# A GLA, cross attention and mixture-of-experts decoder layer: output stage on PSUM banks 2 and 3, gate levels on banks 0 and 1, cross attention waiting per bank

**Profiler page.** The page is one execution under the profiler, slowest core; times in us unless marked ns, Lnnn a source line. Parts: engine busy times, 40 slices in busy tenths (PEclk is TensorE's granted clock), DMA queues, the critical chain, the costliest instruction groups (busy, mean ns, idle before and its releaser), DMA issues.

```text
span 1092.0 us, 19525 instructions
## 1 busy us (share of the span) xinstructions
PE 747.6 (68%) x7690; PEld 492.6 (45%) x7690; DVE 543.3 (50%) x1441; ACT 396.0 (36%) x844; POOL 278.8 (26%) x260
## 2 busy tenths in 40 slices
PE   0375785685686686687587587355589899999900
PEld 0154444444444445445345345223468566666600
DVE  3765545555555544554554533522665433333357
ACT  0546145235236226226225312334324344444300
POOL 3131211221121121031031011046437122222265
PEclk9986657656657656557656655555789999999955
DMA  5430000000000000000000000680012111111134
GB/s 195 159 126 2 1 2 1 1 2 1 1 2 1 1 2 1 1 2 2 1 2 1 1 2 1 207 311 5 1 39 103 44 59 58 58 58 58 51 109 134
DMA packets 39876, 49.27 MB, mean 45 GB/s; under 512 B 5649, under 2 KB 31983, under 8 KB 39788
## 3 DMA queue, kind: packets, MB, share of 16 engines
q1 hardware_dynamic: 34796, 37.51, 10.4%
q0 software_dynamic: 3072, 8.39, 2.5%
q10 hardware_dynamic: 1920, 2.13, 0.6%
HBM read 31.51 MB, written 16.52 MB: 44 GB/s over the span
## 4 chain that ended last, share of the span: by engine, by line
PE 58%; DVE 22%; ACT 11%; issue 4%; DMA 2%; POOL 2%; ACTq 0%; POOLq 0%; SPq 0%; DVEq 0%
PE psum L887 9%; PE psum L763 6%; PE psum L909 5%; PE psum L746 3%; ACT late L1122 3%; PE psum L766 3%; PE psum L785 3%; PE psum L774 3%; PE psum L779 3%; PE psum L734 2%; DVE late L1495 2%; PE psum L833 2%; PE psum L703 2%; PE psum L847 2%; POOL early L530 2%
## 5 line engine op out<-in xcount | busy, mean ns | idle before, releaser
L473 POOL TENSOR_TENSOR early<-early 128x256 f32<-128x256 f32 x56 | 47.3, 845 | 292.4 <-PE psum L668 250.1
L887 PE MATMUL psum<-early,late 128*128 x468 | 107.4, 379 | 0.7 <-issue 0.6
L520 POOL TENSOR_TENSOR late<-late 128x512 bf16<-128x512 f32 x39 | 42.5, 1090 | 145.4 <-ACT late L1202 145.4
L1402 DVE TENSOR_TENSOR early<-early 128x256 f32<-128x256 f32 x56 | 23.7, 424 | 106.5 <-PE psum L668 106.5
L763 PE MATMUL psum<-late 32*77 32x256 f32 x256 | 63.7, 646 | 17.8 <-ACT late L1122 17.4
L1122 ACT ACTIVATE late<-psum 77x512 f32<-77x512 f32 x64 | 34.5, 587 | 95.0 <-PE psum L766 95.0
L887 PEld LDWEIGHTS psum<-early,late 128*128 128x128 bf16 x468 | 45.8, 98 | 47.4 <-issue 1.1
L1682 DVE TENSOR_TENSOR late<-late,psum 128x512 f32<-128x512 f32 x39 | 26.9, 691 | 69.1 <-PE psum L887 66.0
L909 PE MATMUL psum<-early,late 128*128 x468 | 57.3, 273 | 0.0
L459 POOL TENSOR_TENSOR early<-x,early 128x512 f32<-128x512 f32 x40 | 51.2, 1302 | 6.7 <-DMA x<-in_x 6.7
L504 POOL TENSOR_TENSOR early<-early 128x1024 bf16<-128x1024 f32 x20 | 42.5, 2138 | 38.1 <-ACT early L1153 38.1
(11 more groups left out here) (279 smaller groups left out, 1731.0 us busy)
## 6 DMA issues: line engine op xcount, KB each, us to landing
x_slots<-zeros SPq DMA_DIRECT2D x1, 4992.0 KB, 20.9
late<-x_slots SPq DMA_DIRECT2D x39, 128.0 KB, 2.1
y_slots<-late SPq DMA_DIRECT2D x39, 128.0 KB, 1.7
early<-in_w1T SPq DMA_DIRECT2D x8, 512.0 KB, 10.6
early<-in_w3T SPq DMA_DIRECT2D x8, 512.0 KB, 10.3
early<-in_w2T SPq DMA_DIRECT2D x8, 512.0 KB, 10.5
x<-in_x SPq DMA_DIRECT2D x8, 256.0 KB, 10.0
out<-late SPq DMA_DIRECT2D x16, 128.0 KB, 2.6
```

The lines of the kernel that those rows point to most:

```text
L473: e.tensor_tensor(Kv[:, :, :, 0], Kv[:, :, :, 0], F_[:, :, :, 1:2].to_broadcast([P, DC, nb, h]), ALU.mult).then_inc(*lev_g.of(b, f"k{n}"))
L520: e.tensor_tensor(tl_r[k % 2], h_r[k % 2], th_r[k % 2], ALU.subtract).then_inc(*th_g.of(k, "lo"))
L887: mm = e.matmul(bank[:], xx[:, d, :], w_part(expert + 1, half, part, d * F, F), start=pi == 0 and d == 0, stop=pi == 2 and d == DC - 1)
```

**Timings so far.**

- time, median of 3 runs: 1092.33 us (1091.43 to 1093.49)
- the profiled execution's own time: 1093.83 us
- its span: 1092.0 us
- PE (TensorE matmul) busy: 747.6 us, 68%
- DVE (VectorE) busy: 543.3 us, 50%
- ACT (ScalarE) busy: 396.0 us, 36%
- POOL (GpSimd) busy: 278.8 us, 26%
- chain that ended last: PE 58%, DVE 22%, ACT 11%, issue 4%

**Task.**

```python
# gated linear attention, per head
S = exp(g_t)[..., None] * S + k_t[..., None] * v_t[..., None, :]
o_t = einsum('bhk,bhkv->bhv', q_t, S)
x = layernorm(x + bitlinear(o * silu(g), no, wo))
# cross attention
scores = where(mask == 0, -1e9, einsum('bhqd,bhkd->bhqk', Q, K) / sqrt(16))
x = layernorm(x + einsum('bhqk,bhkd->bhqd', softmax(scores), V).merge_heads() @ W_o.T + b_o)
# experts
x = layernorm(x + sum_top2(weight_e * mlp_e(x)) + mlp_shared(x))
```

**Change tried.** The output stage writes banks 2 and 3, and the levels use only banks 0 and 1. A level therefore waits for the copy of the level before it, where it waited for that of two before. The wait for the router of sequence b - 1 moves from the output stage of sequence b to the start of its cross attention; the output stage waits for its own predecessor's last read. In the cross attention the score and probability matmuls, the maxima and the exponentials wait for and release each of the two banks by itself. The constants of the model times change, and with them the fixed order on every engine.

```diff
-        PER = 66.0
-        LEV = 4.2
-        T_QUANT, T_TURN, T_PROJ, T_GATE, T_LEV = 0.0, 25.0, 30.0, 51.0, 58.0
+        PER = 62.0
+        LEV = 3.6
+        T_QUANT, T_TURN, T_PROJ, T_GATE, T_LEV = 0.0, 24.0, 29.0, 48.0, 55.0
         T_OUT = T_LEV + 9 * LEV
-        T_X = T_OUT + 22.0
-        T_R = T_X + 37.0
+        T_X = T_OUT + 23.0
+        T_R = T_X + 55.0
         T_W = (B - 1) * PER + T_X
         T_FFN = (B - 1) * PER + T_R + 6.0
...
-        def pair_of(n):
-            return 2 * (n % 2)
-
-        def heads_of(n):
-            k = pair_of(n)
-            return psum[:, k:k + 2, :]
+        heads = psum[:, 0:2, :]
...
                 T = b * PER + T_LEV
                 q, k, Q = q_r[b % 2], k_r[b % 2], Q_r[b % 2]
                 for n, h in enumerate([0] + LEVELS):
-                    heads = heads_of(b * 9 + n)
                     queries = q if h == 0 else Q
                     yield T + LEV * n
-                    if n >= 2:
-                        w.wait_ge(*lev_v.at(b, f"c{n - 2}"))
+                    if n == 0:
+                        w.wait_ge(*lev_a.at(b - 1, "off"))
                     else:
-                        w.wait_ge(*lev_a.at(b - 1, "c7" if n == 0 else "off"))
+                        w.wait_ge(*(lev_v if n < 7 else lev_a).at(b, f"c{n - 1}"))
                     if n == 0:
...
                 yield T + LEV * 8
-                heads = heads_of(b * 9 + 8)
-                w.wait_ge(*lev_a.at(b, "c6"))
+                w.wait_ge(*lev_a.at(b, "c7"))
...
-                    bank = banks[6 + i]
+                    bank = banks[2 + i]
                     w.wait_ge(*lev_a.at(b, "off"))
                     w.wait_ge(*lev_a.at(b, "A"))
                     w.wait_ge(*proj_a.at(b, f"v{i}"))
-                    if b == 0:
-                        w.wait_ge(*con_v.at(0, "bo"))
-                    else:
-                        w.wait_ge(*rout_a.at(b - 1, "x2T"))
-                        w.wait_ge(*rout_v.at(b - 1, "sub"))
+                    w.wait_ge(*out_v.at(b - 1, f"r{i}"))
...
-                        mm = e.matmul(banks[6 + i][:, 0:D], yT_r[i][:, c, :], w_chunk("woT", c, 0, D), start=c == 0, stop=c == VC - 1)
+                        mm = e.matmul(banks[2 + i][:, 0:D], yT_r[i][:, c, :], w_chunk("woT", c, 0, D), start=c == 0, stop=c == VC - 1)
...
             def cross(b):
                 xq = xq_r[b % 2]
                 yield T + 0.5
                 w.wait_ge(*out_v.at(b, "x1"))
+                if b == 0:
+                    w.wait_ge(*con_v.at(0, "bo"))
+                else:
+                    w.wait_ge(*rout_a.at(b - 1, "x2T"))
+                    w.wait_ge(*rout_v.at(b - 1, "sub"))
                 for c in range(DC):
...
                 for m in range(2 * NT):
                     i, gp = divmod(m, 2)
-                    yield T + 7.0 + 1.6 * m
-                    w.wait_ge(*(x_v.at(b, f"mx{m - 1}") if m else x_v.at(b, "q1")))
+                    yield T + 8.5 + 2.6 * m
                     w.wait_ge(*con_v.at(0, "drop"))
-                    for g in (2 * gp, 2 * gp + 1):
-                        e.matmul(banks[6 + g % 2][:, 0:2 * DC * S2].rearrange("p (n k) -> p n k", k=S2), ident_bf[:], bcast(drop[:, i, :], 2 * DC), start=True, stop=False)
+                    for u in range(2):
+                        w.wait_ge(*(x_v.at(b, f"mx{2 * m - 2 + u}") if m else x_v.at(b, "q1")))
+                        e.matmul(banks[6 + u][:, 0:2 * DC * S2].rearrange("p (n k) -> p n k", k=S2), ident_bf[:], bcast(drop[:, i, :], 2 * DC), start=True, stop=False)
                     for c in range(DC):
-                        for g in (2 * gp, 2 * gp + 1):
-                            mm = e.matmul(banks[6 + g % 2][:, 2 * c * S2:2 * (c + 1) * S2], xq[32 * g:32 * g + 32, c, i * P:(i + 1) * P],
+                        for u in range(2):
+                            g = 2 * gp + u
+                            mm = e.matmul(banks[6 + u][:, 2 * c * S2:2 * (c + 1) * S2], xq[32 * g:32 * g + 32, c, i * P:(i + 1) * P],
                                           xkz[32 * g:32 * g + 32, c, b].rearrange("p e k -> p (e k)"), start=False, stop=c == DC - 1)
-                    mm.then_inc(*x_p.of(b, f"s{m}"))
-                yield T + 14.5
+                            if c == DC - 1:
+                                mm.then_inc(*x_p.of(b, f"s{2 * m + u}"))
+                yield T + 21.0
                 w.wait_ge(*x_v.at(b, "lo"))
                 tb = banks[6][:].bitcast(BF16)
...
                 for m in range(2 * DC):
                     c, gp = divmod(m, 2)
-                    yield T + 16.0 + 2.6 * m
-                    w.wait_ge(*(x_a.at(b, f"e{2 * m - 1}") if m else x_a.at(b, "mT")))
+                    yield T + 22.5 + 4.0 * m
+                    w.wait_ge(*x_a.at(b, "mT"))
                     w.wait_ge(*con_a.at(0, "pick"))
                     for u in range(2):
-                        for g in (2 * gp, 2 * gp + 1):
-                            e.matmul(banks[6 + g % 2][0:S2, u * L:(u + 1) * L], xkz[32 * g:32 * g + 32, c, b, u, :], xq[32 * g:32 * g + 32, c, :], start=u == 0, stop=False)
-                    for g in (2 * gp, 2 * gp + 1):
+                        for k in range(2):
+                            g = 2 * gp + k
+                            if m and u == 0:
+                                w.wait_ge(*x_a.at(b, f"e{2 * m - 2 + k}"))
+                            e.matmul(banks[6 + k][0:S2, u * L:(u + 1) * L], xkz[32 * g:32 * g + 32, c, b, u, :], xq[32 * g:32 * g + 32, c, :], start=u == 0, stop=False)
+                    for k in range(2):
                         for u in range(2):
-                            mm = e.matmul(banks[6 + g % 2][0:S2, u * L:(u + 1) * L], pick[0:KH, (g * DC + c) * 2 + u, :], shift[0:KH, :], start=False, stop=u == 1)
-                    mm.then_inc(*x_p.of(b, f"p{m}"))
-                yield T + 27.0
+                            mm = e.matmul(banks[6 + k][0:S2, u * L:(u + 1) * L], pick[0:KH, ((2 * gp + k) * DC + c) * 2 + u, :], shift[0:KH, :], start=False, stop=u == 1)
+                        mm.then_inc(*x_p.of(b, f"p{2 * m + k}"))
+                yield T + 38.5
                 w.wait_ge(*x_a.at(b, "e7"))
...
                 for m in range(2 * DC):
                     c, gp = divmod(m, 2)
                     for u in range(2):
-                        yield T + 17.3 + 2.6 * m + 0.7 * u
+                        yield T + 25.0 + 4.0 * m + 0.6 * u
                         g = 2 * gp + u
-                        w.wait_ge(*x_p.at(b, f"p{m}"))
+                        w.wait_ge(*x_p.at(b, f"p{2 * m + u}"))
                         w.wait_ge(*x_p.at(b - 1, "sum"))
                         w.wait_ge(*con_p.at(0, "v3"))
                         e.activation(pT[:, c, g], banks[6 + g % 2][0:S2, :].rearrange("p (e t) -> p e t", e=2), ACT.Exp).then_inc(*x_a.of(b, f"e{2 * m + u}"))
...
                 for m in range(2 * NT):
                     i, gp = divmod(m, 2)
-                    yield T + 7.6 + 1.6 * m
-                    w.wait_ge(*x_p.at(b, f"s{m}"))
-                    for g in (2 * gp, 2 * gp + 1):
-                        mm = e.tensor_reduce(mx[:, i, g], banks[6 + g % 2][:, 0:2 * DC * S2].rearrange("p (c e k) -> p c e k", c=DC, e=2), AX.X, ALU.max)
-                    mm.then_inc(*x_v.of(b, f"mx{m}"))
-                yield T + 13.7
+                    for u in range(2):
+                        yield T + 10.2 + 2.6 * m + 0.5 * u
+                        w.wait_ge(*x_p.at(b, f"s{2 * m + u}"))
+                        e.tensor_reduce(mx[:, i, 2 * gp + u], banks[6 + u][:, 0:2 * DC * S2].rearrange("p (c e k) -> p c e k", c=DC, e=2), AX.X, ALU.max).then_inc(*x_v.of(b, f"mx{2 * m + u}"))
+                yield T + 20.2
 
                 m16 = mx.rearrange("p i g c e -> p i (g c e)")
...
```

More of the change, by code:

```diff
@@ L306, in decoder_layer @@
         x_g = steps("x_g", "bo")
-        x_p = steps("x_p", "x1T q s0 s1 s2 s3 mT p0 p1 p2 p3 av sum wo")
-        x_v = steps("x_v", "q0 q1 mx0 mx1 mx2 mx3 hi rest mid lo co x b0 a0 b1 a1 ve m1 m2 m3 m4 x0 x1")
+        x_p = steps("x_p", "x1T q s0 s1 s2 s3 s4 s5 s6 s7 mT p0 p1 p2 p3 p4 p5 p6 p7 av sum wo")
+        x_v = steps("x_v", "q0 q1 mx0 mx1 mx2 mx3 mx4 mx5 mx6 mx7 hi rest mid lo co x b0 a0 b1 a1 ve m1 m2 m3 m4 x0 x1")
         x_a = steps("x_a", "x1T mT e0 e1 e2 e3 e4 e5 e6 e7 lnd rec ln rs")
@@ L709, in outputs @@
                     w.wait_ge(*out_v.at(b, f"i{i}"))
-                    tb = banks[6 + i][:].bitcast(BF16)
+                    tb = banks[2 + i][:].bitcast(BF16)
                     for c in range(VC):
@@ L780, in cross @@
                 mm.then_inc(*x_p.of(b, "sum"))
-                yield T + 33.0
+                yield T + 48.0
                 w.wait_ge(*x_v.at(b, "co"))
@@ L1093, in outputs @@
                     w.wait_ge(*out_p.at(b - 1, f"o{i}"))
```

(34 more changed lines are left out.)

**Effect.** New time over old: 0.9764, so faster.

The changed kernel takes 1067.55 us (median of 4 runs, 1064.75 to 1068.37) against 1092.91 us for the kernel before in the same comparison: a ratio of 0.9764, 95% interval 0.9743 to 0.9786. It is faster by 25 us, where 104 us were forecast; the time lies outside the range.

What follows compares the result with a forecast made beforehand. The bound was the loop through banks 6 and 7, with outputs, cross and router in sequence, 83.3 us per sequence. Seven periods at 68.5 us save 104 of 1092 us, giving 988 us, range 950 to 1030.

Steps and rivals of the forecast that it cites:

- The output stage leaves the loop, 22.5 us: Loop through banks 6 and 7: taking out the output stage's 22.5 us span leaves 60.8 us for cross and router.
- Interleaving brings the remaining 57 us to 68 or 69: Cross attention loop: matmuls of outputs, projections and levels placed between its own bring the period to 68 to 69 us.
- The 11.5 us: Cross attention loop: the time allowed for interleaved work, between 57 us and the forecast period of 68.5 us.
- Waits per bank, 4 us a sequence: Cross attention: about half of each exponential pair, and of the maxima, runs beside matmuls, estimated at 4 us.
- TensorE's floor near 60 us and its clock: TensorE's 59.94 us busy in one sequence's stretch set a period floor near 60 us at the present clock, 0.62.
- the fear of a lower clock: Matmuls moved between those of the cross attention may run at its clock of 0.50 instead of 0.75.
- The 19.65 us: Matmuls of outputs, projections and levels outside the cross attention, 19.65 us in a stretch of 34.42 us, must go inside.
- the levels on one pair cost little: Rival: TensorE waits for each level's copy, overlap lost, period 85 us or so, about 1105 us; slower given 0.04.

**Why the prediction was wrong.**

The main cause of the outcome: every engine takes its instructions in one fixed order, and the new order put two things into the loop of the cross attention. The next sequence's output stage stands right behind the sums of the cross attention, and on VectorE and ScalarE steps of other stages (levels, quantise, gates) stand ahead of the cross attention's own. In the period compared, the loop lost 16.4 us behind the sums, but 14.1 us came back: 9.4 in the front (the cross attention up to its sums) and 4.7 in the output stage. A period takes 82.0 us instead of 84.3, or on the average of six 81.7 instead of 83.6, where 68.5 were forecast. With the element work of levels and quantise narrowed, and instructions, order and matmuls kept, the front fell from 52.8 to 44.5 us and the period to 74.1.

- **"The output stage leaves the loop, 22.5 us": wrong in what left.** On TensorE the first output matmul of sequence b + 1 now starts 0.8 us behind the last sum of sequence b, and the next cross attention still waits for the end of that output stage. What left the loop is the rest of the cross attention and the router, 17.2 us, of which 0.8 us remain. With the new banks under the old order the kernel took 1095.51 us, ratio 1.0014: a free bank moves nothing while the order stays. With cross attention and router placed 24 us later in the model times that fix the order, the output stage did leave the loop; even so a period took 78.5 us on average of two, and the kernel 1048.32 us.

- **"Interleaving brings the remaining 57 us to 68 or 69": the mis-sized term.** The 11.5 us were worked out from TensorE's busy time. With cross attention and router placed later, the loop without the output stage came to 78.5 us, 21.5 us more than 57. The 57 themselves were near: the last period of that kernel, beside which no further sequence is quantised or projected, took 59.0 us. The rest of the interleaved work thus cost some 19.5 us a period there, where 11.5 were allowed for all of it.

  In the changed kernel the front of the cross attention grew from 43.4 to 52.8 us. In the chain of waits over that front, the pieces of the cross attention itself sum to 27.6 us (41.1 before) and those of levels, quantise and gates to 23.6 us (1.2 before): the waits of the cross attention were filled, and then more. In the maxima loop VectorE's busy time went from 6.54 to 13.51 us while the loop went from 11.95 to 17.01; in the loop of the probabilities ScalarE's went from 5.03 to 12.96 us while the loop went from 17.80 to 20.95. With the element work of levels and quantise narrowed, the maxima loop fell to 10.30 us, the front to 44.5 and the kernel to 1026.24 us (ratio 0.9371, against 0.9764 for the change). So 8.3 of the 9.4 us go with element work of other stages on VectorE, ScalarE and GpSimd, and not with the number of matmuls. TensorE's busy time in the front fell by 1.8 us with it, at a granted clock of 0.58 instead of 0.53. How the 8.3 us divide among the engines was not tried.

  The Trainium skill, "PSUM — Partial Sum Buffer", section "Engine vs sequencer instructions", says that the queues of ScalarE, VectorE and GpSimd are strict FIFO. The trace agrees: scores that were ready at 373.74 us had their maxima taken from 375.77 us on, behind steps of the quantise stage.

- **The output stage's 4.7 us.** It grew from 23.7 to 28.4 us and stayed at 28.9 us with the narrowed element work. In the last period of the changed kernel, when no further sequence is quantised or projected, it takes 22.8 us (647.0 to 669.8 us), though the rest of a cross attention stands beside it there too. That points to the projections of sequence b + 2 between its steps; no run took them away alone, so this piece is read from the trace and not shown by an experiment. That last period takes 69.4 us in all. Up to the first output matmul it is 46.6 us long, where the period shown above has 53.5, with the levels of the last sequence still in it:

```profile
600.40:647.00 46.60, 38.77 (x607) 23.35 (x606) 15.29 (x35) 11.11 (x22) 7.29 (x8) 0.54 0.01 2
```

- **"Waits per bank, 4 us a sequence": wrong.** With them undone the kernel took 1068.92 us, ratio 0.9772, and with them 1067.55 us, 0.9764; the intervals overlap nearly whole, and the periods are 82.3 and 82.0 us. As the likely reason the trace shows that there was little left to save: in the front TensorE's probability matmuls waited 1.8 us in all for exponentials before, 2.5 us in the changed kernel with these waits undone and 1.0 us with them. That reason is read from the trace, not tried by itself.

- **TensorE's floor near 60 us and its clock: no limit here.** A period has 60.0 us of busy time before and 61.1 us after, at a granted clock of 0.58 in both; the fear of a lower clock did not come true. The kernel with narrowed element work kept 59.69 us in 74.10 us. The 19.65 us that the prediction gave to outputs, projections and levels hold 4.4 us of the cross attention's output projection and of the router.

- **Right: the direction, and that the levels on one pair cost little.** New banks with the levels on one pair under the old order cost 0.14% (0.04 to 0.25%). Under the new order TensorE stands idle for 12.1 us of the front, and 11.9 of these are in front of the cross attention's own matmuls, so the level matmuls waited for next to nothing.

- **Where the 25 us come from.** In the profiles (29.1 us) 4.1 us lie before the first cross attention; six periods save 11.4 us together; the seventh falls from 78.74 to 69.35 us, which is 9.4 us, as no quantise and project stages are left to interleave; 4.2 us lie behind it. The banks alone gave nothing, and the waits per bank nothing that could be measured, so the gain hangs on the new order, which the new banks allow. The new order without the new banks was not run.

**What to carry to other kernels.**

Where one fixed order feeds engines that take instructions strictly in turn, a freed buffer is worth what the order makes of it: before pricing it, look up which instruction of each engine stands behind the one that is released. A stage that leaves the loop does not vanish; its small dependent steps, and those of the other stages, move into the waits of the loop that is left, and they must be priced on each engine of that loop (here VectorE and ScalarE), not on the busiest one. A period in which part of the interleaved work is missing, as the last one, shows in the trace of the changed kernel roughly what that work costs: here 69.4 us instead of 82.0.

**What the runs showed of the hardware.**

A VectorE instruction on 128 x 2 elements can take seven times as long beside GpSimd. The view of one such line in the changed kernel (min, median and max ns):

```profile
L1229 DVE TENSOR_TENSOR st<-st x32: 160/160/1191, 27.3 to 668.4; 128x2 f32<-128x2 f32 x32
```

The seven slow ones lie beside GpSimd's normalisation (L454, 128 x 512, 1.3 us each); the kernel before had them too, but not on the chain of waits. With that normalisation narrowed to 0.2 us each from the third sequence on, none of these steps took more than 0.2 us from there on. The Trainium skill, "SBUF — State Buffer", section "Who interferes with whom", says that a VectorE instruction with two SBUF inputs contends with a GpSimd instruction that reads SBUF; 0.16 against 1.19 us agrees with it. The step behind it (L1231), with one tensor input, took 1.20 us beside GpSimd as well, so two inputs are not the only case.
